# Degrees from a GpSimd sum, routing of early tiles between the logits, and a first tile loaded between two rounds of scatters

**Trace summary.** The page is one execution under the profiler, slowest core; times in us unless marked ns, Lnnn a source line. Parts: engine busy times, 40 slices in busy tenths (PEclk is TensorE's granted clock), DMA queues, the critical chain, the costliest instruction groups (busy, mean ns, idle before and its releaser), DMA issues.

```text
span 2540.1 us, 45579 instructions
## 1 busy us (share of the span) xinstructions
PE 2262.4 (89%) x13150; PEld 1590.3 (63%) x13151; DVE 1349.9 (53%) x2914; ACT 1036.4 (41%) x2352; POOL 627.6 (25%) x773
## 2 busy tenths in 40 slices
PE   6999948888888888895999999999789999979998
PEld 4444424544445554683888888888565474548886
DVE  3223327888888888534555555555530025183444
ACT  2006522333333333222777777777432102334443
POOL 3001127777777777303000000000300000000000
PEclk9998869999999999875999999999899999989999
DMA  8605566767777677827343043003420010120000
GB/s 218 166 8 123 142 160 180 193 186 198 194 195 201 191 201 192 295 80 275 142 163 150 17 158 147 17 25 149 149 114 1 13 67 0 59 74 1 17 9 16
DMA packets 209556, 310.18 MB, mean 122 GB/s; under 512 B 56919, under 2 KB 144661, under 8 KB 204968
## 3 DMA queue, kind: packets, MB, share of 16 engines
q1 hardware_dynamic: 161862, 177.56, 22.3%
q0 software_dynamic: 39600, 125.00, 17.4%
q10 hardware_dynamic: 8034, 6.84, 0.8%
HBM read 247.09 MB, written 63.55 MB: 122 GB/s over the span
## 4 chain that ended last, share of the span: by engine, by line
PE 61%; issue 11%; DVE 7%; DMA 5%; SPq 4%; POOL 3%; another core or an unknown queue 3%; ACT 3%; ACTq 1%; DVEq 1%; POOLq 1%
PE psum L2170 12%; PE psum L2299 5%; PE psum L2214 4%; PE psum L2332 4%; SPq L710 4%; PE psum L2160 3%; PE psum L2161 3%; PE psum L2162 3%; PE psum L2243 3%; PE psum L2232 3%; PE psum L1918 3%; PE psum L2206 3%; PE psum L2022 2%; POOL xn_T L929 2%
## 5 line engine op out<-in xcount | busy, mean ns | idle before, releaser
L929 POOL DMA_INDIRECT xn_T<-sender_table,wide x372 | 379.8, 1021 | 161.3 <-issue 86.1
L2022 PE MATMUL psum<-big_b,wide 128*32 128x256 f32 (+2 forms) x3680 | 285.0, 397 | 5.4 <-POOL wide L953 5.1
L2170 PEld LDWEIGHTS psum<-xn_T,big_b 128*128 128x128 f32 x2048 | 261.9, 191 | 21.2 <-issue 3.2
L1989 PE MATMUL psum<-w_hi,h_slot 128*128 128x512 f32 x372 | 169.3, 455 | 114.0 <-DVE big_b L1523 58.7
L2170 PE MATMUL psum<-xn_T,big_b 128*128 128x128 f32 x2048 | 265.1, 275 | 0.0
L2022 PEld LDWEIGHTS psum<-big_b,wide 128*32 128x32 f32 x3680 | 173.2, 111 | 136.2 <-issue 64.9
L1115 ACT ACTIVATE wide<-psum 128x384 f32<-128x384 f32 x45 | 22.1, 491 | 422.0 <-PE psum L2033 263.4
L1682 DVE TENSOR_TENSOR w_lo<-wide,w_hi 128x512 fp32r<-128x512 f32 x184 | 127.4, 692 | 120.1 <-ACT w_hi L1206 116.0
L2160 PE MATMUL psum<-w_hi,hid_hi 128*128 128x512 f32 x368 | 175.4, 477 | 13.2 <-DVE w_lo L1682 7.2
L1521 DVE TENSOR_TENSOR big_b<-psum,xn_T 128x512 f32<-128x512 f32 x184 | 127.0, 690 | 110.5 <-DMA xn_T<-sender_table,wide 90.3
L1989 PEld LDWEIGHTS psum<-w_hi,h_slot 128*128 128x128 f32 x372 | 72.0, 194 | 168.2 <-issue 136.9
(11 more groups left out here) (390 smaller groups left out, 4162.1 us busy)
## 6 DMA issues: line engine op xcount, KB each, us to landing
big_a<-in_L_ffn_W SPq DMA_DIRECT2D x12, 2048.0 KB, 13.8
big_b<-in_L_ffn_W SPq DMA_DIRECT2D x12, 2048.0 KB, 13.6
h_slot<-edge_hidden SPq DMA_DIRECT2D x186, 128.0 KB
wide<-in_L_ffn_W SPq DMA_DIRECT2D x8, 2048.0 KB, 23.6
edge_hidden<-h_hi SPq DMA_DIRECT2D x84, 128.0 KB
edge_hidden<-h_lo SPq DMA_DIRECT2D x84, 128.0 KB
tokens_sorted<-zeros SPq DMA_DIRECT2D x2, 3712.0 KB, 26.9
adj_dram<-big_a SPq DMA_DIRECT2D x1, 6400.0 KB, 27.7
```

What stands on the lines that cost most here:

```text
L929: nc.gpsimd.indirect_dma_start(out=sent[q][:, j, :], out_offset=None, in_=sender_table, in_offset=bass.IndirectOffsetOnAxis(ap=indices[j], ...
L1989: nc.tensor.matmul(tile_w[q % 2][:, j, :], h3_slot[q][:, j, :], w4_hi[:, :], start=True, stop=False)
L2022: nc.tensor.matmul(msg_psum[k].rearrange("p (c u) -> p c u", u=MUL)[bands[g], cols, :], hot_y[q][:, j, y, :], p[:, of, :], start=False, st ...
L2170: last = nc.tensor.matmul(psum[:, f % UP_BANKS, 0:P], ew1[a][:, c, f * P:f * P + P], tile_T[:, c, :], start=(c == 0), stop=(c == C - 1))
```

**Old kernel.**

| what | us |
|---|---|
| median of 3 runs | 2556.16 |
| the profiled execution: its own time | 2541.64 |
| the profiled execution: its span | 2540.1 |
| TensorE matmul busy | 2262.4 (89% of the span) |
| VectorE busy | 1349.9 (53%) |
| ScalarE busy | 1036.4 (41%) |
| GpSimd busy | 627.6 (25%) |

**Reference program.**

```python
msg0 = segment_sum(m0, receiver); msg1 = segment_sum(m1, receiver)
o0, o1 = _lin_irreps(msg0, msg1, W_out0, W_out1)   # "conv", added to x
...
h = _layernorm(x)                                  # "hx", transposed as "hT"
logits = h @ w_r.T + b_r                           # 8 experts
top2 = top_k(logits, 2); gate = softmax(top2)
y = sum over the 2 chosen experts e of gate[e] * (gelu(h @ W1[e] + b1[e]) @ W2[e] + b2[e])
...
deg = segment_sum(1, dst)                          # adjacency with self loops, summed over sources
dinv = 1 / sqrt(deg)                               # used by both convolutions of layer 1
```

**Patch.** The ten `degree` keys become one. GpSimd adds the ten slabs of the transposed adjacency into one of 128 x 1280 (nine adds, in `wide`), and TensorE sums its columns with ten one-column matmuls ahead of the last logits. The normalized rows move from `wide` to the places of the messages that have been read. VectorE finds experts and counts members of tiles 0 to 6, of 7 and 8, and of 9 apart, between the biases of the last logits. GpSimd scatters the first slots of all tiles, waits, issues the load of the first tile, and then scatters the second slots. ScalarE's wait for all scatters ahead of the expert loop goes. The semaphores of the three `h3` splits in the edge stage become one with the same order of counts.

```diff
                 yield ("conv", t)
-                yield ("degree", t)
                 if t >= 3:
                     yield ("logits", t - 3)
...
                 yield from [("logits", t - 1), ("hT", t)]
+            yield ("degree",)
             yield ("logits", NT - 1)
...
-        hx_rows = grid(wide, NT * D, NT, D)
+        adj_sum = wide[:, 4 * D:4 * D + NP]
+        hx_rows = msg_rows[:, :, 0:D]
...
             sp.wait_ge(adj_stored, 16)
-            for t in range(NT):
-                drained(sp, ("degree", t))
+            sp.wait_ge(consts_ready, 4 + NT - 1)
             expert_weights(0, 0, 1)
             expert_weights(0, 0, "lo")
             for t in range(NT):
                 filled(sp, ("conv", t))
+            drained(sp, ("degree",))
             expert_weights(0, 0, "hi")
-            sp.wait_ge(rows_scattered, 16 * TOP * NT)
+            sp.wait_ge(first_rows_scattered, 16 * NT)
+            sp.wait_ge(second_rows_scattered, 16 * NT)
...
+            pool.wait_ge(adj_turned, NB + 4)
+            for a in range(1, NT):
+                nc.gpsimd.tensor_tensor(adj_sum, adj_T[:, 0, :] if a == 1 else adj_sum, adj_T[:, a, :], ALU.add).then_inc(consts_ready, 1)
+                pool.wait_ge(consts_ready, 4 + a)
...
-            for t in range(NT):
-                for k in range(TOP):
+            for k, scattered in enumerate((first_rows_scattered, second_rows_scattered)):
+                for t in range(NT):
...
-            pool.wait_ge(rows_scattered, 16 * TOP * NT)
-            pool.dma_start(tile_rows, tokens_sorted[0:P, :]).then_inc(tile_loaded, 16)
+                pool.wait_ge(scattered, 16 * NT)
+                if k == 0:
+                    pool.dma_start(tile_rows, tokens_sorted[0:P, :]).then_inc(tile_loaded, 16)
...
-                full, free = filled(act, ("degree", t))
-                nc.scalar.activation(dinv[:, t:t + 1], full[:, 0:1], ACT.Sqrt).then_inc(free, 1)
...
             for t in range(NT - 2, NT):
                 expert_inputs(t)
+            full, free = filled(act, ("degree",))
+            nc.scalar.activation(dinv[:, :], full[:, 0:NT], ACT.Sqrt).then_inc(free, 1)
...
-            act.wait_ge(rows_scattered, 16 * TOP * NT)
             act.wait_ge(tiles_ready, 1)
...
+            find_experts(0, NT - 3)
+            add_router_bias(NT - 3)
+            count_members(0, NT - 3)
+            find_experts(NT - 3, NT - 2)
+            add_router_bias(NT - 2)
+            find_experts(NT - 2, NT - 1)
+            count_members(NT - 3, NT - 1)
+            add_router_bias(NT - 1)
+            find_experts(NT - 1, NT)
+            count_members(NT - 1, NT)
+            dve.wait_ge(members_ready, 1)
             nc.vector.tensor_tensor(gap[:, :], top_val[:, :, 1], top_val[:, :, 0], ALU.subtract).then_inc(gap_ready, 1)
...
                 elif key[0] == "degree":
-                    pe.wait_ge(adj_turned, NB + 4)
+                    pe.wait_ge(consts_ready, 4 + NT - 1)
                     out_b, full = claim(pe, key)
-                    for a in range(NT):
-                        last = nc.tensor.matmul(out_b[:, 0:1], adj_T[:, a, tile_cols[key[1]]], ones_col[:, :], start=(a == 0), stop=(a == NT - 1))
+                    for t in range(NT):
+                        last = nc.tensor.matmul(out_b[:, t:t + 1], adj_sum[:, tile_cols[t]], ones_col[:, :], start=True, stop=True)
                     last.then_inc(full, 1)
```

More of the change, by code:

```diff
@@ L306, in graph_block_kernel @@
         h3_out_free = [sem(f"h3_out_free{a}") for a in range(PAIRS)]
-        h3_split = [sem(f"h3_split{a}") for a in range(PAIRS)]
+        h3_split = sem("h3_split")
         half_loaded = [sem(f"half_loaded{q}") for q in range(HALVES)]
@@ L550, in graph_block_kernel @@
         routers_ready = sem("routers_ready")
-        rows_scattered = sem("rows_scattered")
+        first_rows_scattered = sem("first_rows_scattered")
+        second_rows_scattered = sem("second_rows_scattered")
         ew1_loaded = [sem(f"ew1_loaded{a}") for a in range(2)]
@@ L706, in _ @@
                 for a in range(PAIRS):
-                    sp.wait_ge(h3_split[a], i + 2)
+                    sp.wait_ge(h3_split, i * PAIRS + a + 4)
                     for part, h3 in enumerate((h3_hi[a], h3_lo[a])):
@@ L980, in _ @@
                         in_=hx_rows[0:r, t, :], in_offset=None,
-                        bounds_check=(TILES + 2) * P - 1, oob_is_err=False).then_inc(rows_scattered, 16)
-            pool.wait_ge(rows_scattered, 16 * TOP * NT)
-            pool.dma_start(tile_rows, tokens_sorted[0:P, :]).then_inc(tile_loaded, 16)
+                        bounds_check=(TILES + 2) * P - 1, oob_is_err=False).then_inc(scattered, 16)
+                pool.wait_ge(scattered, 16 * NT)
+                if k == 0:
+                    pool.dma_start(tile_rows, tokens_sorted[0:P, :]).then_inc(tile_loaded, 16)
             pool.wait_ge(tile_transposed, 1)
@@ L1075, in _ @@
                         if layer == 2:
-                            act.wait_ge(h3_split[a], i + 1)
+                            act.wait_ge(h3_split, i * PAIRS + a + 1)
                             dst = h3_out[a]
@@ L1082, in _ @@
             act.wait_ge(span_ready, 1)
-            for a in range(PAIRS):
-                act.wait_ge(h3_split[a], 1 + TURNS)
+            act.wait_ge(h3_split, PAIRS * (1 + TURNS))
             act.sem_inc(step_ready, 8)
@@ L1465, in split_hidden @@
                 nc.vector.tensor_tensor(h3_lo[a][:, :, :], out_pair, h3_hi[a][:, :, :].bitcast(F32), ALU.subtract)\
-                    .then_inc(h3_split[a], 1)
+                    .then_inc(h3_split, 1)
             def settle_turn(ins, a, turn):
@@ L1472, in _ @@
             for a in range(PAIRS):
-                dve.sem_inc(h3_split[a], 1)
+                dve.sem_inc(h3_split, 1)
                 edge_inputs(a, 0, 1)
@@ L1481, in _ @@
                 split_hidden(a, TURNS - 1, (TURNS - 1) * 3 + 6)
-            for a in range(PAIRS):
-                dve.wait_ge(h3_split[a], 1 + TURNS)
+            dve.wait_ge(h3_split, PAIRS * (1 + TURNS))
             dve.sem_inc(hot_low_ready, 8)
@@ L1572, in add_router_bias, with find_experts, count_members @@
                 nc.vector.tensor_tensor(logits[:, t, :], full[:, 0:EX], router_bias[:, :], ALU.add).then_inc(free, 1)
+            def find_experts(t0, t1):
+                for t in range(t0, t1):
+                    drained(dve, ("logits", t))
+                    last = nc.vector.max(top_val[:, t, :], logits[:, t, :])
+                settle(last)
+                for t in range(t0, t1):
+                    last = nc.vector.max_index(top_idx[:, t, :], top_val[:, t, :], logits[:, t, :])
+                settle(last)
+            def count_members(t0, t1):
+                settle(nc.vector.tensor_copy(choice_f[:, :, t0:t1], top_idx[:, t0:t1, 0:TOP].rearrange("p t k -> p k t")))
+                ids = iota_nodes[:, 0:EX].unsqueeze(1).to_broadcast([P, t1 - t0, EX])
+                for k in range(TOP):
+                    last = nc.vector.tensor_tensor(chosen[:, k, t0:t1, :], ids,
+                                                   choice_f[:, k, t0:t1].unsqueeze(2).to_broadcast([P, t1 - t0, EX]), ALU.is_equal)
+                settle(last)
+                settle(nc.vector.tensor_tensor(member[:, t0:t1, :], chosen[:, 0, t0:t1, :], chosen[:, 1, t0:t1, :], ALU.add))
+                if t1 == NT:
+                    settle(nc.vector.tensor_scalar(member[:, NT - 1, :], member[:, NT - 1, :], real_row[:, :], None, ALU.mult))
+                for t in range(t0, t1):
+                    counted = nc.vector.tensor_tensor(members_before[:, t + 1, :], members_before[:, t, :], member[:, t, :], ALU.add)
+                    if t < NT - 1:
+                        settle(counted)
+                    else:
+                        counted.then_inc(members_ready, 1)
             numbers = {}
@@ L1588, in _ @@
                                             ALU.subtract, ALU.mult).then_inc(ln_ready[2], 1)
[L1590 to L1595, removed]
-            nc.vector.tensor_tensor(gap[:, :], top_val[:, :, 1], top_val[:, :, 0], ALU.subtract).then_inc(gap_ready, 1)
[L1597 to L1612, removed]
+            find_experts(0, NT - 3)
[9 more added lines that the diff above has]
+            dve.wait_ge(members_ready, 1)
+            nc.vector.tensor_tensor(gap[:, :], top_val[:, :, 1], top_val[:, :, 0], ALU.subtract).then_inc(gap_ready, 1)
             full, free = filled(dve, ("rank",))
@@ L1659, in _ @@
                 nc.vector.tensor_tensor(x_rows[:, t, :], full, x_rows[:, t, :], ALU.add).then_inc(free, 1)
-            for t in range(NT):
-                drained(dve, ("degree", t))
+            drained(dve, ("degree",))
             nc.vector.reciprocal(dinv[:, :], dinv[:, :]).then_inc(dinv_ready, 1)
```

**Forecast.** The prediction took one serial path between edge and expert loops as the limit, with TensorE bounding the chain and the expert loop. Savings of 18 + 3 + 12 = 33 us took 2556 to about 2523 us, range 2508 to 2540.

**After the run.** Faster: a run takes 1.6% less time than it did.

The changed kernel takes 2514.58 us (median of 4 runs, 2508.76 to 2516.1) against 2555.65 us for the kernel before: a ratio of 0.9835, 95% interval 0.9808 to 0.9862. That is 41 us, where 33 were forecast.

What follows compares the result with a forecast made beforehand.

Steps and rivals of the forecast that it cites:

- Degree groups: In the chain over tiles, bound by TensorE: nine of ten groups of 2.13 us leave, 19 us, taken as 18 us.
- The adds: Nine GpSimd adds ahead of the one degree group: late for it only if they take over 6 us each.
- The tenth group: Degree matmuls kept ahead of the last logits: claimed to fill part of the wait for the copy of hT.
- Routing of early tiles: First maximum to rank matmul: 5.5 us falls to about 2.3 with one last tile left, a gain of 3 us.
- The first tile ahead of second slots: Before the expert loop: ten scatters, not twenty, precede the tile's load; tile 12.4 us earlier, 12 us counted.
- Nothing is given back later: Expert loop, bound by TensorE: savings ahead stay; second scatters and second expert's weights hide behind a tile of work.
- The other side: Slower end: GpSimd adds over 10 us each end after 1146, TensorE waits; about 2565 us, chance 0.03 slower by over 0.5%.

**Why the forecast held, and which term was mis-sized.**

The forecast was 2523 us by a sum of 33 us; measured were 2514.58 us and about 41 us, inside the stated range. The main cause of the gain is TensorE's work that left the loop over tiles: with only the degree sums moved to GpSimd the kernel took 2536.05 us against 2554.51, and the stretch from the edge loop's last flush to the last bias fell from 95.66 to 74.24 us.

- **Degree groups, forecast 18 us: mis-sized; the chain shrank by 22.4 us.** The forecast took nine groups at 2.13 us, 19.2 us, less a little for the tenth, and three further terms were not priced.
  - TensorE's clock. From the first to the last conv result the loop took 63.76 us before. With the changed kernel's adds replaced by short copies it took 36.58 us, with the clock granted in full; that is 27.2 us less, 8 us more than the nine groups. Before, 31 us of it ran at a mean of 0.73 with TensorE busy throughout. In the two traces with long degree groups in the loop (the kernel before, and the one with only the scatters and the tile's load changed) low stretches are there (0.73 over 31 us; 0.82 over 11 us and 0.77 over 15 us), and all seven falls in them came at the end of a degree group or up to 1.2 us behind it. In the four traces without long groups, the loop past its first 6 us fell below full speed only behind a wait of TensorE, and not behind each. So the low clock went with the groups, and its end is part of the gain. Why it fell under a TensorE without idle was not isolated. The Trainium skill, page "TensorE: Matmul & The Clock Gate", section "What's actually happening", has the lower level as the default, which activity releases. The falls behind 2.3 us of idle fit that; a wait of 2.87 us with only the degree sums moved, behind which the clock stayed at 1.00, and the falls of before, with no idle in the rows, stay open.
  - The adds. They took 3.0 us each (26.7 us for nine). By the changed kernel's rows they would have been late for the degree group only at 7.2 us each (from 1059.19 to 1123.60); the forecast put this at 6 us and looked only at when they end. While they ran, VectorE's normalization of tile 0 took 3.12 us and not 0.55, TensorE stood 2.26 us, then ran at 0.67 for 5 us. With the adds left out the loop took 36.58 us and not 39.76: they cost 3.2 us there. The whole stretch from flush to last bias was 3.9 us shorter, but the rest lies ahead of the first conv result, where the six traces differ by up to 4 us. The Trainium skill, page "SBUF — State Buffer", section "SBUF: two separate sides", says of the port pair that VectorE and GpSimd share that, when VectorE runs in a two-port mode or with two SBUF inputs, whoever starts first gets it "for the whole instruction; the other fully blocks". The trace fits: the long instruction ended within 0.3 us of an add's end, and all were 0.55 us without the adds; in which mode it ran no row shows.
  - The tenth group. It fills the wait for the last copy, as forecast, but TensorE was at half speed there by then: it took 4.06 us and not 2.13, of which the copy hid about 0.6 us. The way from the last conv to the last bias grew by 1.7 us, from 13.5 to 15.2 (1126.50 to 1140.02, and 1114.30 to 1129.48).
  - Together: 19.2 and 8.0 us, less 3.2 and 1.7, are 22.3 us. That the term missed by only 4.4 us is partly luck, as the gain in clock and the two costs cancel in part.
- **Routing of early tiles, forecast 3 us: right in the trace, 3.8 us.** From the last bias to the rank matmul it took 5.68 us before and 1.86 after. With only the degree sums moved, and all tiles still routed at the end, it stayed at 5.67 us. No run has this part alone.
- **The first tile ahead of second slots, forecast 12 us: 12.6 us.** From first scatter to the first tile's transposes it took 35.58 us before and 23.01 after; with only the scatters and the tile's load changed 23.23 us, and the kernel took 2543.98 us against 2554.51. The forecast had the tile arrive just as TensorE ended the b2 products. In fact it came about 3 us ahead of that end, because its load took 3.0 us and not the 7.4 us that it took beside the second expert's weights, and TensorE's b2 now ends the stretch. The size held all the same, because both limits had been forecast within 1 us of each other.
- **Nothing is given back later: not contradicted.** From the first tile's transposes to the end it took 1352.35 us before and 1353.43 after. In the four other traces it took 1354.70 to 1356.08 us, also where only the degree sums had moved, so with one trace of before a loss of up to some 4 us is not excluded.
- **The other side** (adds of over 10 us that hold TensorE ahead of the degree group) did not come; the adds cost time, but through VectorE. Its sum was also off: nine adds of 10 us from 1045.8, when GpSimd was last busy, would end at 1136 and not after 1146.

The parts add up by their stretches: 21.4 us with only the degree sums moved, 12.35 us with only the scatters and the load changed, and 3.8 us for the routing, read from the trace, make 37.6 us, against 38.75 us for the whole change. By the kernels' medians the first two are 18.5 and 10.5 us, with the routing 32.8 us against 41; the 95% interval of each measured gain reaches 6 to 7 us to either side, so this difference is not resolved.

**What to carry to other kernels.**

Work that left the engine which bounds the stretch counted in full here, and for more: 27.2 us of the loop, with the adds left out, where its durations made 19.2. Read the granted clock of the stretch before sizing it by durations at full speed. Work that moves to GpSimd has to be asked two things, when it ends and which VectorE instructions run beside it; nine adds that ended 38 us ahead of the group that needs them still cost 3.2 us in the loop. When one transfer is pulled forward, look up what the waiting engine does until then: here the b2 products, ending some 22 us after the first scatter, are the new limit, and a load of 3.0 us in place of 7.4 gained nothing more.

**What the runs showed of the hardware that was not expected.**

TensorE's granted clock fell to a mean of 0.73 over 31 us in which the engine was busy without a gap, with a group of twenty passes of one-column fp32 matmuls in every tile; with those groups cut to one matmul it stayed at 1.00 for 31 us of the same stream. All seven falls in the two loops with such groups came at a group's end or up to 1.2 us behind it, while the groups themselves ran at full speed (2.13 us). Beside a 128 x 1280 add of GpSimd (3.0 us), a VectorE instruction of 0.55 us was stretched to 3.12 us, and one on 128 x 1 elements of 0.16 us to as much as 2.09 us (with only the degree sums moved), while additions that read PSUM beside the same adds kept their 0.29 us.
